# Scattering routed results in the block loop, and beginning the feed-forward loads inside attention

### What does this kernel compute?

```python
x = x + attention(layernorm(x), ctx, mask)       # causal, 16 heads of 64, W_O and b_O at the end
h = layernorm(x) * gamma + beta
shared = silu(h @ q(shared_w1).T) @ q(shared_w2).T      # q: weights to -1, 0, 1 times a row scale
probs = softmax(h @ router_w.T); e = argmax(probs)      # one expert per token
routed = max(probs) * (silu(h @ q(w1[e]).T) @ q(w2[e]).T)
out = x + shared + routed
```

### What does the change do?

Two things are done.

- Each row of `h` carries the number of its token in a 257th column, and `rows_in` is filled beforehand with zeros and, in that column, with numbers past the last token. In the block loop GpSimd copies the column to integers (`token`) and scatters the block's result straight to `y_tok` in token order, three blocks behind. The load of a later block waits for that copy (`f_id`). Results have four buffers instead of two. After the loop there remain a plain load of `y_tok` in four pieces and the additions, three of which now stand behind each of the last four shared additions; the output leaves two tiles at a time.
- `wo`, `bv`, `rows`, the first two pieces of `zs`, the first half of x and six of the 18 weight halves are loaded by the queue inside attention, between its last four units. Their buffers are laid out so that both parts can hold them. The bias row and the number that decides on the second attention are made at the end of attention's block.

```diff
+class Early:
+    def load_heads(self, sp, zt, p, done):
+        sp.dma_start(self.zs[:, p % 2], zt.rearrange("h p (c q) -> c p h q", q=2 * P)[p]).then_inc(done, 16)
+    def load_rows(self, sp, half):
+        half_rows = slice(half * NT // 2, (half + 1) * NT // 2)
+        sp.dma_start(self.x2[:, half_rows], self.ap["x"].rearrange("(t p) d -> p t d", p=P)[:, half_rows]).then_inc(self.r_x[half], 16)
+    def load_weights(self, sp, k):
+        sp.dma_start(self.ww[:, k % NW], self.ap["w"][k]).then_inc(self.r_w[k % NW], 16)
...
 # attention_seen_keys, SyncE
+            def prefetch(turn):
+                for s in s_proj:
+                    sp.wait_ge(s, at(turn, s, NU))
+                for k in range(2):
+                    sp.wait_ge(s_kd[k], at(turn, s_kd[k], C[s_kd[k]]))
+                    sp.wait_ge(s_qd[k], at(turn, s_qd[k], C[s_qd[k]]))
+                    sp.wait_ge(s_zo[k], at(turn, s_zo[k], 16))
+                sp.dma_start(early.wo[:], early.ap["wo"]).then_inc(early.r_in, 16)
+                sp.dma_start(early.bv[:], early.ap["bv"]).then_inc(early.r_in, 16)
+                sp.dma_start(early.rows[:], early.ap["rows"]).then_inc(early.r_in, 16)
+                early.load_heads(sp, zt, 0, early.r_z[0])
+            def prefetch_more(p):
+                if p == NU - 3:
+                    early.load_rows(sp, 0)
+                    early.load_weights(sp, 0)
+                if p == NU - 2:
+                    early.load_weights(sp, 1)
+                    early.load_weights(sp, 2)
+                if p == NU - 1:
+                    early.load_heads(sp, zt, 1, early.r_z[1])
+                    for k in range(3, NW):
+                        early.load_weights(sp, k)
...
                 go(z_out, 0)
+                if last and p == NU - 4:
+                    prefetch(turn)
+                if last:
+                    prefetch_more(p)
...
 # attention_seen_keys, TensorE, behind its schedule
+            pe.wait_ge(early.r_in, 48)
+            pe.wait_ge(s_lo[V_], at(HQ - 1, s_lo[V_], NU))
+            for g in range(HP):
+                last = pe.matmul(pps[:, 0, 0:D], early.bv[:, g:g + 1].to_broadcast([P, P]), early.wo[:, g, :], start=(g == 0), stop=(g == HP - 1))
+            last.then_inc(early.r_bo, 1)
+            pe.wait_ge(s_near, 3)
+            pe.matmul(sps[:, 0, 0:1], ones[:], nears[:], start=True, stop=True).then_inc(s_count, 1)
...
 # feed_forward, SyncE
-            for d, s in ((wo, "wo"), (bv, "bv"), (rows, "rows")):
-                sp.dma_start(d[:], ap[s]).then_inc(r_in, 16)
-            heads_in(0)
-            sp.dma_start(x2[:, 0:QT], xv[:, 0:QT]).then_inc(r_x[0], 16)
-            weights_in(0)
-            sp.dma_start(ident[:], ap["ident"]).then_inc(r_id, 16)
             sp.dma_start(wr[:], ap["wr"]).then_inc(r_wr, 16)
-            heads_in(1)
-            weights_in(1)
-            weights_in(2)
-            sp.dma_start(x2[:, QT:], xv[:, QT:]).then_inc(r_x[1], 16)
-            weights_in(3)
-            weights_in(4)
+            early.load_rows(sp, 1)
             for p in range(2, NP):
                 heads_in(p)
-                weights_in(2 * p + 1)
                 weights_in(2 * p + 2)
-            weights_in(NHALF - 1)
-            sp.wait_ge(r_gp, 1)
-            sp.dma_start(rows_in.rearrange("(n p) d -> p n d", p=P),
-                         zero[:].rearrange("p (o d) -> p o d", o=1).to_broadcast([P, NB, D])).then_inc(r_fill, 16)
+                weights_in(2 * p + 3)
+            sp.wait_ge(r_gp, 2)
+            row_blocks = rows_in.rearrange("(n p) d -> p n d", p=P)
+            sp.dma_start(row_blocks[:, :, 0:D], zero[:].rearrange("p (o d) -> p o d", o=1).to_broadcast([P, NB, D])).then_inc(r_fill, 16)
+            sp.dma_start(row_blocks[:, :, D:], nobody[:].rearrange("p (n o) -> p n o", o=1), allow_slow_non_contiguous=True).then_inc(r_fill, 16)
...
             def step(i):
-                n = i(-2)
-                if there(n):
-                    after(sp, f_yb, n)
-                    sp.dma_start(rows_out.rearrange("(n p) d -> n p d", p=P)[number(n)], yb[:, n[1] % 2]).then_inc(f_st[n[1] % 2], 16)
                 n = i(4)
                 if there(n):
                     if isinstance(n[0], int) and n[1] == 0:
                         sp.wait_ge(f_sct, 16 * NT)
                     after(sp, f_ht, i(2))
+                    after(sp, f_id, i(2))
                     sp.dma_start(hb[:, n[1] % 2], rows_in.rearrange("(n p) d -> n p d", p=P)[number(n)]).then_inc(f_ld[n[1] % 2], 16)
             schedule(sp, step)
+            for k in range(4):
+                sp.wait_ge(f_st[k], 16 * ((NB - 1 - k) // 4 + 1))
             for b in range(B):
-                sp.wait_ge(f_sum, QT * (b + 1))
-                sp.dma_start(out.rearrange("(t p) d -> p t d", p=P)[:, b * QT:(b + 1) * QT], x2[:, b * QT:(b + 1) * QT, :]).then_inc(f_out, 16)
-            sp.wait_ge(f_out, 16 * B)
+                sp.dma_start(yrt[:, b * QT:(b + 1) * QT], y_tok.rearrange("(t p) d -> p t d", p=P)[:, b * QT:(b + 1) * QT]).then_inc(f_rt[b], 16)
+            for t in range(0, NT, 2):
+                sp.wait_ge(f_sum, t + 2)
+                sp.dma_start(out.rearrange("(t p) d -> p t d", p=P)[:, t:t + 2], x2[:, t:t + 2, :]).then_inc(f_out, 16)
+            sp.wait_ge(f_out, 16 * NT // 2)
...
 # feed_forward, GpSimd, behind the scatter of h
-            for n in (NB - 2, NB - 1):
-                pool.wait_ge(f_st[n % 2], 16 * (n // 2 + 1))
-            for t in range(NT):
-                pool.indirect_dma_start(yrt[:, t, :], None, rows_out, bass.IndirectOffsetOnAxis(ap=slot[:, t:t + 1], axis=0)).then_inc(f_rt[t // QT], 16)
+            for i in range(NB + 3):
+                if i < NB:
+                    pool.wait_ge(f_ld[i % 2], 16 * (i // 2 + 1))
+                    pool.tensor_copy(token[:, i:i + 1], hb[:, i % 2, D:]).then_inc(f_id, 1)
+                n = i - 3
+                if n >= 0:
+                    pool.wait_ge(f_id, n + 1)
+                    pool.wait_ge(f_yb, n + 1)
+                    pool.indirect_dma_start(y_tok, bass.IndirectOffsetOnAxis(ap=token[:, n:n + 1], axis=0), result(n), None).then_inc(f_st[n % 4], 16)
...
 # feed_forward, VectorE, the end
             for t in range(QT):
                 shared_add(3, t)
-            for t in range(NT):
+                for i in range(EARLY * t, EARLY * (t + 1)):
+                    routed_add(i)
+            for t in range(EARLY * QT, NT):
                 routed_add(t)
```

More of the change, by code:

```diff
@@ L53, in wait_alone, with over, __init__, sem @@
     eng.sem_inc(passed, 1)
-def attention(nc, ap, zt):
+NW = 6
+W1 = KT * F
+NE1 = NE + 1
+def over(nc, pieces):
+    held = ExitStack()
+    with held:
+        return {name: held.enter_context(nc.sbuf_tensor(name, shape, dt)) for name, shape, dt in pieces}
+class Early:
+    def __init__(self, nc, ctx, ap):
+        early = over(nc, [
+            ("hb", [P, 2, D + 1], F32), ("yb", [P, 2, D], F32), ("free_a", [P, 24], F32),
+            ("t1_first", [P, NE - 1, KT, F], F32), ("wo", [P, HP, D], F32),
+            ("ww", [P, NW, W1], F32), ("zero", [P, D], F32), ("free_b", [P, 512], F32),
+            ("free_c", [P, 4096], F32), ("rows", [P, 3, D], F32), ("bv", [P, HP], F32), ("free_d", [P, 504], F32),
+            ("ident", [P, P], F32), ("x2", [P, NT, D], F32),
+            ("free_e", [P, 3816], F32), ("zs", [P, 2, HP, 2 * P], F32), ("absolute", [P, W1], F32)])
+        self.hb, self.yb, self.wo, self.ww, self.zero, self.rows, self.bv, self.ident, self.x2, self.zs, self.absolute = (
+            early[n] for n in ("hb", "yb", "wo", "ww", "zero", "rows", "bv", "ident", "x2", "zs", "absolute"))
+        def sem(name):
+            return ctx.enter_context(nc.semaphore(name))
+        self.r_in, self.r_bv, self.r_bo = sem("r_in"), sem("r_bv"), sem("r_bo")
+        self.r_x, self.r_z, self.r_w = ([sem(f"{n}{k}") for k in range(m)] for n, m in (("r_x", 2), ("r_z", 2), ("r_w", NW)))
+        self.ap = ap
+    def load_heads(self, sp, zt, p, done):
[5 more added lines that the diff above has]
+        sp.dma_start(self.ww[:, k % NW], self.ap["w"][k]).then_inc(self.r_w[k % NW], 16)
+def layer(nc, ap, zt, rows_in, y_tok, scales, out):
+    with ExitStack() as ctx:
+        early = Early(nc, ctx, ap)
+        attention(nc, ap, zt, early)
+        feed_forward(nc, ap, zt, early, rows_in, y_tok, scales, out)
+def attention(nc, ap, zt, early):
     with ExitStack() as ctx:
@@ L65, in attention, with attention_seen_keys @@
         future = sb("future", [P, B, QT])
-        attention_seen_keys(nc, ap["x"], ap["ctx_t"], ap["mask"], ap["wkq"], ap["wv"], ap["bkq"], ap["ident"], zt, xh, xl, lowest, future)
-        attention_all_keys(nc, ap, zt, xh, xl, lowest, future)
-def attention_seen_keys(nc, x, ctx_t, mask, wkq, wv, bkq_d, ident_d, zt, xh, xl, lowest, future):
```

(145 more changed lines are left out.)

32 lines of the change are left out of this document (6 added, 26 removed).

### What did one profiled run look like?

How to read it: one execution, slowest core, us unless ns; L and a number is a source line. 1 busy time by engine, 2 the same in 40 slices (tenths; PEclk the granted TensorE clock), 3 DMA queues, 4 the chain that set the end, 5 groups by cost and what they waited for, 6 DMA issues and landing times. The chain is left out here.

```text
span 665.4 us, 12351 instructions
## 1 busy us (share of the span) xinstructions
PE 578.9 (87%) x3649; PEld 512.7 (77%) x3650; DVE 526.5 (79%) x1490; ACT 463.7 (70%) x1182; POOL 369.0 (55%) x450
## 2 busy tenths in 40 slices
PE   2779999999999999999999986097999797899970
PEld 2568899999999999999999974086988685688860
DVE  5878999988989989889888895028898975688734
ACT  2559788888888888888888885038576755355520
POOL 4756768766688756587666763145756546000054
PEclk9998999999999999999999998587998879999975
DMA  9764676767766668667666640497559163233226
GB/s 310 191 152 93 173 171 154 172 160 186 186 156 157 162 166 202 168 159 173 161 156 158 158 112 21 153 369 256 179 203 304 36 238 119 61 101 102 81 79 190
DMA packets 57920, 108.54 MB, mean 163 GB/s; under 512 B 7369, under 2 KB 31103, under 8 KB 57599
## 3 DMA queue, kind: packets, MB, share of 16 engines
q1 hardware_dynamic: 56319, 103.56, 56.4%
q0 software_dynamic: 1536, 4.20, 1.9%
HBM read 38.76 MB, written 18.64 MB: 86 GB/s over the span
## 5 line engine op out<-in xcount | busy, mean ns | idle before, releaser
L318 POOL TENSOR_TENSOR sc<-sc,rc 128x128 f32<-128x128 f32 (+3 forms) x256 | 176.3, 720 | 113.2 <-DVE rc L709 113.2
L548 ACT ACTIVATE sc<-sc,nm 128x128 f32<-128x128 f32 (+3 forms) x256 | 140.6, 552 | 0.0
L689 DVE CUSTOM_DVE_ANT_0 sc<-sps,madd 128x512 f32<-128x512 f32 (+3 forms) x256 | 119.6, 486 | 22.8 <-PE sps L434 21.0
L715 DVE TENSOR_TENSOR pl<-tps,ph 128x512 fp32r<-128x512 f32 (+1 forms) x192 | 111.3, 593 | 13.5 <-ACT ph L559 12.9
L434 PE MATMUL sps<-kk,qq 128*128 128x128 f32 (+3 forms) x512 | 106.8, 332 | 2.8 <-DVE mx L689 2.8
L559 ACT ACTIVATE ph<-tps 128x512 fp32r<-128x512 f32 (+1 forms) x192 | 96.5, 520 | 16.4 <-PE tps L449 15.5
L449 PE MATMUL tps<-ident,sc 128*128 128x128 f32 x640 | 94.4, 277 | 7.6 <-DVE pl L715 5.0
L434 PEld LDWEIGHTS sps<-kk,qq 128*128 128x128 f32 x512 | 81.9, 193 | 11.4 <-DVE mx L689 3.3
L449 PEld LDWEIGHTS tps<-ident,sc 128*128 128x128 f32 x640 | 74.4, 142 | 16.3 <-DVE pl L715 6.9
L462 PE MATMUL zps<-ph,vv 128*128 128x512 f32 (+3 forms) x256 | 79.6, 321 | 1.3 <-DVE pl L715 1.3
L462 PE MATMUL zps<-pl,vv 128*128 128x512 f32 (+3 forms) x256 | 73.7, 325 | 0.0
(11 more groups left out here) (190 smaller groups left out, 1421.4 us busy)
## 6 DMA issues: line engine op xcount, KB each, us to landing
kk<-kqt SPq DMA_DIRECT2D x128, 256.0 KB, 4.4
qq<-kqt SPq DMA_DIRECT2D x128, 128.0 KB, 2.4
ww<-in_w SPq DMA_DIRECT2D x18, 512.0 KB, 6.9
zt<-zz SPq DMA_DIRECT2D x32, 256.0 KB, 2.8
zs<-zt SPq DMA_DIRECT2D x8, 1024.0 KB, 6.5
s<-scales SPq DMA_DIRECT2D x1, 3456.0 KB
rows_in<-zero SPq DMA_DIRECT2D x1, 2944.0 KB, 12.6
hb<-rows_in SPq DMA_DIRECT2D x23, 128.0 KB, 2.1
```

What stands on the lines that cost most here:

```text
L318: pool.tensor_tensor(e, e, rc[:, n % NSB, i:i + 1].to_broadcast([P, S_W[i]]), ALU.mult).then_inc(s_nrm, 1)
L548: last = act.activation(e, e, ACT.Exp, bias=nm[:, n % NSB, i:i + 1], scale=SCALE, accum_out=rs[:, n % NSB, i:i + 1])
L689: last = dve.tensor_tensor_reduce(out=sc[:, n % NSB, S_OFF[i]:S_OFF[i] + S_W[i]], in0=sps[:, where, col:col + S_W[i]], in1=madd[:, b, S_OF ...
L715: dve.tensor_tensor(pl[:, n % 2, o:o + w], tps[:, (n + m) % 2, 0:w], ph[:, n % 2, o:o + w].bitcast(F32), ALU.subtract).then_inc(s_pl[m], 1)
```

### What were the times without the change?

| | us |
|---|---|
| median of 3 runs (lowest, highest) | 665.54 (665.05, 668.16) |
| the profiled execution: its own time, and its span | 667.35, 665.4 |
| last VectorE instruction of attention ends | 415.63 |
| first load of the feed-forward part is issued | 425.08 |
| first projection matmul starts | 438.03 |
| block loop on the chain of waits, first transpose to last `yb` | 569.86 to 634.87 |
| last addition ends | 662.04 |

### Did it help?

Change in run time: -3.6%.

The changed kernel takes 641.35 us (median of four, 640.53 to 642.6) against 666.78 us of the kernel before on the same chip: ratio 0.9635, 95% interval 0.9599 to 0.9671, so 24 us less. The profiled execution took 642.01 us with a span of 640.3 us.

What follows compares the result with a forecast made beforehand. The prediction took both seams, the feed-forward part's start and the end, as bounded by waits, not by TensorE. Savings of 13 us and 9.5 us, in all 22.5 us, gave 643.5 us, range 635 to 653.

Steps and rivals of the forecast that it cites:

- The start: Start of the feed-forward part: loads and bias product move into attention's last units; 13 us saved in sum.
- The 13 us between the part's first load and the projection: Feed-forward start: projection, 12 us after the first loads before, would start near 426.5 instead of 438.20, 11.5 us earlier.
- The 10.20 us wait for a weight load: After two projection tiles: only 1.5 us counted as gain, since weight conversion on GpSimd and VectorE takes over the pace.
- the seam: Between attention and feed-forward part: the latter begins about 1 us later, as TensorE does the bias product at attention's end.
- The end: After the last block: 16 gathers give way to a plain load, seven routed additions remain; 652.6 instead of 662.0, 9.5 us.
- the way to a loss: Block loop: loads wait for GpSimd's copy behind a scatter, 1 us more per 23 blocks; about 669 us, slower 0.03.
- The other half of that way to a loss: Attention's end: slowed by the early loads too, part of the case giving about 669 us; slower 0.03.

### Why was the prediction right?

**Main cause.** Two thirds of the 24 us come from the start of the feed-forward part. With the early loads, the early bias product and the early number alone the kernel took 648.9 us against 665.0 us before (ratio 0.9761). In the traces the first projection moves from 22.4 us behind attention's last addition to 6.3 to 6.5 us, and those 16 us survive to the block loop. The scatter inside the loop, alone, gave 657.9 us (ratio 0.9908, 6 us).

**The start: forecast 13 us, measured 16 to 17.** The mechanism was right: loads landing, then the bias product, then the projection, each waited for in turn. Its parts:

- The 13 us between the part's first load and the projection are gone as forecast. With the product alone put back, and the loads still early, 3.4 to 4.2 us came back before the loop; the remaining 9 or so belong to the loads, by difference.
- The 10.20 us wait for a weight load in the kernel before was rightly counted as small, at 1.5 us. From the first projection to the loop it took 131.9 us with the wait and 130.8 us without it; the kernel with the scatter alone still has such a wait, of 10.79 us, and took 129.5 us. So its price can't be told from nothing. The weight conversion on GpSimd and VectorE sets the pace behind it: there the chain has 4.4 us of GpSimd for every pair of tiles, in all traces.
- The mis-sized term was the seam, the stretch from attention's last addition to the feed-forward part's first load. The prediction let the feed-forward part begin 1 us later, because TensorE does its bias product at attention's end; it began 3.1 us earlier. The kernel before has two small loads, the reduction to the number that skips the second attention, and a code fetch in this seam, 9.4 us in all. The code came last there: its last packet ended at 423.4 us, 2.7 us after the 8 KB load had landed, and the feed-forward part's first load followed 1.6 us later. In the changed kernel the number is ready at attention's end, the loads stand under the condition, and the code came 9 us before the jump, which leaves 6.3 us. That the place of the fetch counts is shown by two runs: with the bias product back at its old place the code was fetched inside the seam, which took 11.2 us, and with the product made at both places it was fetched before it, and the seam took 6.4 us. How the 3.1 us divide between code, loads and number was not measured. With the 8 KB load alone put back into the seam, now behind the early loads, the seam took 13.4 us and the kernel 650.3 us.

**The end: forecast 9.5 us, measured 6.** Here the 16 gathers were to go and seven routed additions to remain. Behind the loop the forecast was good: 9.8 us less from the last `hb` transposition to the end of the span, the 16 gathers replaced by a load that lies beside the shared expert, seven routed additions of 0.4 us behind its last one. But the loop became 3.5 us longer, 58.7 instead of 55.2 us. The prediction had named a way to this, a block's load waiting for GpSimd's copy of the token numbers, which stands behind a scatter, and had priced it at 1 us for each of 23 blocks as the way to a loss. The mechanism was real and cost a sixth of that, while the forecast itself had put it at nothing. The load's lead of two blocks hides most of it: three loads came too late; two of them had also landed late (3.0 and 3.6 us after their issue, where 2.1 is usual), and the one between them was a consequence of the first. TensorE stood idle for 1.6 us more in the loop; the other 1.9 us are the same 362 matmuls being busy for longer (55.46 instead of 53.56 us), which the prediction did not have and whose cause stays open. With the scatter moved one block back, and nothing else, both are gone and the loop took 55.3 us; the time, 639.4 us, is too close to 641.35 us to show it by itself. The size varies: in the five traces with the scatter three blocks behind the loop grew by 1.6 to 3.5 us.

**The other half of that way to a loss** was that the early loads would slow attention's end. They didn't: attention's last addition ends at 413.9 us after and 415.6 us before, within the 412.8 to 415.7 us of all traces.

**In sum** 22.5 us were forecast and 24 to 25 came, with 3 us too little at the start and 3 too much at the end. The total is closer than its parts because the two errors cancel, and that is luck. (665.5 less 22.5 would be 643.0 us and not the 643.5 of the forecast, which changes nothing.)

### What carries over to other kernels?

Where a stage starts with loads, a small product and then its main work, issue the loads into the queue's idle time of the stage before, and count the whole way from the last useful instruction of one stage to the first of the next, small loads, skipped branches and code fetches included. An index that travels with the data saves a gather at the end, but look where the copy of that index stands in its engine's order: put it ahead of the work that waits for the block just finished. A small load that must land soon should not be issued behind megabytes of early ones.

### What did the runs show of the hardware?

- An 8 KB load landed 1.8 us after its issue with only a 64 KB load ahead of it, and 7.5 us after it behind 2.5 MB of early loads.
- Code is fetched by DMA too, in packets of 8 and 16 KB on queues of their own. With the bias product back at the start of the feed-forward part, the code was fetched inside the seam with the early loads under way, and the seam took 11.2 us with no load waited for; with 16 matmuls more in TensorE's code ahead of it the fetch fell before the seam, which took 6.4 us. The Trainium skill, page "Runtime: NRT & Kernel Launch", section "Instruction fetch mechanics", states that a taken branch whose target lies outside the window already fetched forces a DMA fetch before execution goes on. The traces agree: the branch over the second attention is taken in every run, and the seams with instruction packets inside were 9.4 us or more, those without 6.3 to 6.5 us. Of the four with packets three also hold the 8 KB load, so the pair of 11.2 and 6.4 us is the evidence.
- The fetch came later beside the early loads. The first packet of code in the seam started 2.1 to 2.2 us after the number that decides on the second attention was written in the two kernels without early loads, and 7.0 us after it in the kernel with the late product. That the loads held it up is the likely reading; no run tried it alone.
